# Moving work off VectorE's scans, routing the experts earlier, and sharing the low parts of the weights between GpSimd and VectorE

### Which function is being tuned?

```python
def ssm(hidden, z, ...):                  # Mamba block over ctx (4, 256, 128), 256 channels, 16 states
    x = einsum('ed,bld->bel', in_proj_w, hidden)
    u = silu(causal_conv4(x) + conv_b)
    x_dbl = einsum('ke,bel->bkl', x_proj_w, u)     # dt_lo (8), B (16), C (16)
    delta = softplus(dt_proj_w @ dt_lo + dt_proj_b)
    A = -exp(A_log)
    def step(state, xs):
        state = state * exp(d_t[..., None] * A) + (d_t * u_t)[..., None] * B_t[:, None, :]
        return state, einsum('ben,bn->be', state, C_t)
    y = scan(step) + D * u
    return swapaxes(y * silu(z), 1, 2)

def ffn(h):                                # 1 shared and 8 routed experts, H 256, I 512, top 2
    probs = softmax(h @ wg.T); topw, sel = top_k(probs, 2); topw /= topw.sum()
    out = sum_e swiglu(h, gate_w[e], up_w[e], down_w[e]) * expert_w[:, e]
    return out + swiglu(h, shared...)

x = x + ssm(ctx, layernorm(x), ...)        # x (4, 256, 256)
x = x + ffn(layernorm(x))
```

### What was edited?

It moves work and changes sizes; the result computed is the same.

- Ahead of and in the scans: B's columns (`b_t`) are copied by ScalarE and not by VectorE; the second half of `delta * u` is made by GpSimd from a copy that ScalarE makes; the first half of y is gated and added to x by GpSimd, and its sum is taken by ScalarE. All this was VectorE's.
- The last scan is cut into two halves. GpSimd multiplies the first half by C while VectorE scans the second, and VectorE multiplies only the second.
- The router's logits come ahead of the last product of the shared gate, and VectorE makes all routing weights during expert 0 instead of in the turns of experts 0 and 1.
- Three downs stay plain in place of four (expert 7's is now split). The three are fetched together, behind the first 8 split matrices.
- Five low parts out of 22 are made by VectorE, in the turns of experts 3 to 7; GpSimd makes 17, and starts on them after its last part of the scans. ScalarE makes 3 high parts ahead of the experts in place of 5.

```diff
-PLAIN_DOWNS = (1, 3, 5, 7)
+PLAIN_DOWNS = (1, 3, 5)
-SENT_LATE = 3
 PLAIN = {PLACE[i, DOWN]: n for n, i in enumerate(PLAIN_DOWNS)}
 SPLITS = [n for n in range(MATS) if n not in WHOLE and n not in PLAIN]
 TURN = {n: j for j, n in enumerate(SPLITS)}
-FETCH = sorted(range(MATS), key=lambda n: n + (SENT_LATE - 0.5 if n in PLAIN else 0))
+DVE_LOWS = {3: PLACE[2, DOWN], 4: PLACE[5, UP], 5: PLACE[4, DOWN], 6: PLACE[7, UP], 7: PLACE[6, DOWN]}
+DVE_TURNS = [TURN[DVE_LOWS[i]] for i in sorted(DVE_LOWS)]
+POOL_TURNS = [j for j in range(len(SPLITS)) if j not in DVE_TURNS]
+FETCH = WHOLE + SPLITS[:RAW] + sorted(PLAIN) + SPLITS[RAW:]
-HI_FIRST = 5
+HI_FIRST = 3
+        def wait_low(engine, j):
+
+            if j in DVE_TURNS:
+                engine.wait_ge(dve_lo_done, DVE_TURNS.index(j) + 1)
+            else:
+                engine.wait_ge(w_lo_done, POOL_TURNS.index(j) + 1)
@@ TensorE @@
-                pe.wait_ge(*((part_done, u + 1) if u < len(UNITS) - 1 else (last_part_done, 1)))
+                last = u == len(UNITS) - 1
+                if not last:
+                    pe.wait_ge(part_done, u + 1)
                 for n in range(NG):
+                    if last and n == 0:
+                        pe.wait_ge(last_half_part_done, 1)
+                    if last and n == NG // 2:
+                        pe.wait_ge(last_part_done, 1)
-            pe.wait_ge(scan_done, len(UNITS))
-            keep_warm(3)
-            add_states(len(UNITS) - 1)
...
+            pe.wait_ge(x1_first_done, 1)
             turn_x1(0)
+            pe.wait_ge(last_half_scan_done, 1)
+            keep_warm(2)
+            add_states(len(UNITS) - 1)
             keep_warm(1)
-            pe.wait_ge(gated_y_done, KH)
+            pe.wait_ge(gated_y_done, 1)
             keep_warm(1)
+            pe.wait_ge(mean_done, 1)
             centre(0)
+            pe.wait_ge(x1_done, 1)
             turn_x1(1)
             centre(1)
...
+                    if m == GATE and k == KH - 1:
+                        logits()
...
-                    pe.wait_ge(xc_lo_done, KH)
-                    logits()
@@ ScalarE @@
-                if k == 0:
-                    act.wait_ge(xo_in, 16)
-                    nc.scalar.activation(result[:, :], xo_sb[:, :], ACT.Identity, accum_out=xo_sum[:, :]).then_inc(xo_sum_done, 1)
...
+                if k == 0:
+                    nc.scalar.activation(b_t[:, 0, :], ps_bt[:, 0, :], ACT.Identity, scale=live)
+                    nc.scalar.copy(b_t[:, 1, :], ps_bt[:, 1, :]).then_inc(b_t_done, 1)
...
+                    nc.scalar.mul(u_t1[:, :, :], ps_ut[1], 0.5).then_inc(ut_copied, 1)
+                    act.wait_ge(c_in[GROUPS - 1], 16)
+                    nc.scalar.copy(ps_c, c_all[:, NS - NG // 2:, :].rearrange("p n t -> p (n t)")).then_inc(c_copied, 1)
+                    act.wait_ge(y_done, GROUPS)
                     act.wait_ge(gt_done, 1)
+                    nc.scalar.copy(y0[:, :], ps_y[0][:, 0:P]).then_inc(y0_copied, 1)
-            act.wait_ge(c_in[GROUPS - 1], 16)
-            nc.scalar.copy(ps_c, c_all[:, NS - NG:, :].rearrange("p n t -> p (n t)")).then_inc(c_copied, 1)
+            act.wait_ge(x1_first_done, 1)
+            nc.scalar.activation(result[:, :], xo_sb[:, :], ACT.Identity, accum_out=sum0[:, :]).then_inc(sum0_done, 1)
@@ GpSimd @@
+            def half_of_last_parts():
+                u = len(UNITS) - 1
+                some = NG // 2
+                pool.wait_ge(last_half_scan_done, 1)
+                pool.wait_ge(y_done, u - 1)
+                nc.gpsimd.tensor_tensor(part[u % 2][:, 0:some, :], state[u % RING][:, 0:some, OWN:],
+                                        c_all[:, NS - NG:NS - some, :], ALU.mult).then_inc(last_half_part_done, 1)
+
+            def second_du():
+
+                pool.wait_ge(ut_copied, 1)
+                pool.wait_ge(delta_done, KH)
+                nc.gpsimd.tensor_tensor(du_t[:, 1, :, :], u_t1[:, :, :], delta_t[:, 1, :, :], ALU.mult).then_inc(du1_done, 1)
+
+            def first_of_x1():
+
+                pool.wait_ge(xo_in, 16)
+                pool.wait_ge(y0_copied, 1)
+                pool.wait_ge(gate_t_done, 1)
+                nc.gpsimd.tensor_tensor(y0[:, :], y0[:, :], gate_t[:, 0:P], ALU.mult).then_inc(x1_link, 1)
+                pool.wait_ge(x1_link, 1)
+                nc.gpsimd.tensor_tensor(xo_sb[:, 0:P], y0[:, :], xo_sb[:, 0:P], ALU.add).then_inc(x1_first_done, 1)
...
             parts(0)
+            second_du()
             parts(1)
             z_root()
             parts(2)
             parts(3)
             gate_of_z()
             parts(4)
-            split_lo(0, MAT // 2, 0)
             parts(5)
-            split_lo(0, MAT // 2, MAT // 2).then_inc(w_lo_done, 1)
+            first_of_x1()
             parts(6)
-            for j in range(1, len(SPLITS)):
+            half_of_last_parts()
+            for j in POOL_TURNS:
                 split_lo(j).then_inc(w_lo_done, 1)
@@ VectorE @@
-            dve.wait_ge(abs_done, 1)
-            nc.vector.tensor_scalar(b_t[:, 0, :], ps_bt[:, 0, :], live, None, ALU.mult)
-            nc.vector.tensor_copy(b_t[:, 1, :], ps_bt[:, 1, :]).then_inc(b_t_done, 1)
...
+                some = slice(NG // 2, NG)
+                nc.vector.tensor_tensor(part[u % 2][:, some, :], state[u % RING][:, some, OWN:],
+                                        ps_c.rearrange("p (n t) -> p n t", n=NG // 2), ALU.mult).then_inc(last_part_done, 1)
...
+            def last_scan():
+
+                u = len(UNITS) - 1
+                dve.wait_ge(part_done, u - RING + 1)
+                dve.wait_ge(drive_done, u + 1)
+                dve.wait_ge(half_decay_done, 2)
+                half_scan(u, 0).then_inc(last_half_scan_done, 1)
+                dve.wait_ge(decay_done, u + 1)
+                half_scan(u, 1).then_inc(scan_done, 1)
...
-                    gated_y(0)
-                    dve.wait_ge(gated_y_done, 1)
-                    dve.wait_ge(xo_sum_done, 1)
-                    nc.vector.tensor_scalar(sum0[:, :], y_sum[:, 0:1], xo_sum[:, :], None, ALU.add).then_inc(sum0_done, 1)
...
-                    next(routing, None)
+                    if i == 0:
+                        next(routing)
...
+                    if i == 0:
+                        next(routing, None)
+                if i in DVE_LOWS:
+                    j = TURN[DVE_LOWS[i]]
+                    dve.wait_ge(w_hi_done, j + 1)
+                    nc.vector.tensor_tensor(w_lo[j % SPLIT][:, :], w_raw[j % RAW][:, :], w_hi[j % SPLIT][:, :].bitcast(F32),
+                                            ALU.subtract).then_inc(dve_lo_done, 1)
```

More of the change, by code:

```diff
@@ L174, in build @@
         tanh_z = sb("tanh_z", [P, KH, OWN])
-        xo_sum = sb("xo_sum", [P, 1])
-        y_sum = sb("y_sum", [P, KH])
+        y0 = sb("y0", [P, P])
+        u_t1 = sb("u_t1", [P, BLOCKS, P])
+        y_sum = sb("y_sum", [P, 1])
         sum0 = sb("sum0", [P, 1])
@@ L179, in build @@
         half_scale = sb("half_scale", [P, 1])
-        x1 = sb("x1", [P, H])
         xc_t = sb("xc_t", [P, KH, P])
@@ L199, in build @@
         hid_lo = [sb(f"hid_lo{i}", [P, IC, P], F32R) for i in range(2)]
+        hid_plain = tanh_u[:, :, :].rearrange("p k t -> p (k t)").rearrange("p (c t) -> p c t", c=IC)
         result = sb("result", [P, H])
@@ L215, in build @@
         ps_step = [ps_step_b[:, :, 0:P], bank[7][:, 0:BLOCKS * P].rearrange("p (b c) -> p b c", b=BLOCKS)]
-        ps_c = bank[4]
+        ps_c = bank[4][:, 0:NG // 2 * OWN]
         ps_y = [bank[5], bank[6]]
@@ L219, in build @@
         ps_xct = bank[2:4]
[L220 to L224, removed]
+        ps_logits = bank[7][:, 0:E]
+        ps_shifted = bank[7][:, 32:32 + E]
+        ps_prob = bank[7][:, 64:64 + E]
+        ps_rest = bank[7][:, 96:96 + E]
+        ps_one1 = bank[7][:, 128:128 + E]
         ps_gate = bank[0:2]
@@ L252, in build @@
         half_decay_done, half_drive_done = sem("half_decay_done"), sem("half_drive_done")
+        ut_copied, du1_done = sem("ut_copied"), sem("du1_done")
         decay_done, drive_done, scan_done = sem("decay_done"), sem("drive_done"), sem("scan_done")
-        part_done, last_part_done, y_done = sem("part_done"), sem("last_part_done"), sem("y_done")
+        part_done, y_done = sem("part_done"), sem("y_done")
+        last_half_scan_done, last_half_part_done, last_part_done = sem("last_half_scan_done"), sem("last_half_part_done"), sem("last_part_done")
         zstats_link, zmv_done, zn_link, z_done = sem("zstats_link"), sem("zmv_done"), sem("zn_link"), sem("z_done")
@@ L259, in build @@
         gt_done, gate_t_done = sem("gt_done"), sem("gate_t_done")
-        xo_sum_done, gated_y_done, sum0_done, mean_done = sem("xo_sum_done"), sem("gated_y_done"), sem("sum0_done"), sem("mean_done")
+        y0_copied, x1_link, x1_first_done = sem("y0_copied"), sem("x1_link"), sem("x1_first_done")
+        gated_y_done, sum0_done, mean_done = sem("gated_y_done"), sem("sum0_done"), sem("mean_done")
```

(121 more changed lines are left out.)

6 lines of the change are left out of this document (2 added, 4 removed).

### What does the profiler show before the change?

One profiled execution on the slowest core, in us unless ns is written; L12 is line 12 of the kernel. 1 busy time (PEld: TensorE's weight loads), 2 busy tenths in 40 slices (PEclk: granted clock), 3 DMA queues, 4 the chain that ended last, 5 costly groups with the idle time before them and its releaser, 6 DMA issues.

```text
span 87.3 us, 1281 instructions; the slowest of 8 cores (86.1 to 87.3 us)
## 1 busy us (share of the span) xinstructions
PE 80.0 (92%) x413; PEld 62.4 (71%) x413; DVE 49.5 (57%) x94; ACT 59.6 (68%) x106; POOL 70.7 (81%) x59
## 2 busy tenths in 40 slices
PE   3999797898999999989999499999999999999970
PEld 1368385686888895554688198888888897979960
DVE  2005978999998999865454981806063062606310
ACT  5007899999989979969299998669836773232200
POOL 5004119999789999999989999999999999999600
PEclk9999999999999999999999999999999999999999
DMA  2899910599999995899887699997999910000001
GB/s 38 147 237 295 302 75 4 56 140 220 356 355 317 265 360 135 272 178 255 214 246 221 186 270 266 287 233 265 265 281 270 310 56 0 0 0 0 0 0 60
DMA packets 5366, 16.23 MB, mean 186 GB/s; under 512 B 600, under 2 KB 1256, under 8 KB 5360
## 3 DMA queue, kind: packets, MB, share of 16 engines
q1 hardware_dynamic: 5360, 16.16, 67.0%
HBM read 16.02 MB, written 0.14 MB: 185 GB/s over the span
## 4 chain that ended last, share of the span: by engine, by line
PE 72%; DVE 11%; ACT 7%; POOL 5%; issue 2%; ACTq 0%; DVEq 0%
PE drives L386 13%; PE bank L485 10%; PE drives L485 10%; PE drives L528 8%; PE drives L507 8%; PE drives L312 8%; POOL diag_b L724 5%; PE bank L402 4%; PE bank L499 4%; DVE conv L785 3%; ACT w_hi L555 3%; DVE state L832 3%; PE drives L465 2%; PE bank L465 2%; ACT L567 1%
## 5 line engine op out<-in xcount | busy, mean ns | idle before, releaser
L732 POOL TENSOR_TENSOR w_lo<-w_raw,w_hi 128x1024 fp32r<-128x1024 f32 (+1 forms) x22 | 49.6, 2295 | 0.3 <-ACT w_hi L555 0.3
L555 ACT CAST w_hi<-w_raw 128x1024 fp32r<-128x1024 f32 x21 | 21.6, 1055 | 3.6 <-DMA w_raw<-weights 3.6
L386 PE MATMUL drives<-diag_b,du_t 128*128 128x256 f32 x64 | 15.5, 386 | 0.7 <-POOL diag_b L724 0.3
L970 DVE SCALAR_TENSOR_TENSOR decay<-decay,drives 128x512 f32<-128x512 f32 x9 | 6.2, 686 | 17.2 <-ACT decay L671 17.2
L832 DVE TENSOR_TENSOR_SCAN state<-decay,drives 128x1024 f32<-128x1024 f32 x7 | 15.7, 2278 | 0.3 <-ACT decay L617 0.3
L386 PEld LDWEIGHTS drives<-diag_b,du_t 128*128 128x128 f32 x64 | 11.5, 190 | 3.0 <-issue 1.3
L617 ACT ACTIVATE decay<-bank,a_neg 128x255 f32<-128x255 f32 x32 | 12.1, 487 | 0.0
L724 POOL TENSOR_TENSOR diag_b<-par,b_t 128x512 f32<-128x512 f32 (+1 forms) x10 | 8.3, 873 | 3.3 <-DVE b_t L798 3.3
L312 PE MATMUL drives<-filler 128*128 128x512 bf16 (+1 forms) x23 | 8.1, 483 | 2.1 <-DVE filler L779 1.4
L671 ACT ACTIVATE decay<-drives,half_scale 128x512 f32<-128x512 f32 x9 | 6.2, 691 | 5.2 <-PE drives L485 5.2
L741 POOL TENSOR_TENSOR part<-state,c_all 128x512 f32<-128x512 f32 x7 | 8.9, 1273 | 0.7 <-DMA c_all<-c_wire 0.6
(11 more groups left out here) (133 smaller groups left out, 129.2 us busy)
## 6 DMA issues: line engine op xcount, KB each, us to landing
w_raw<-weights SPq DMA_DIRECT2D x21, 512.0 KB, 7.0
diag_b<-weights SPq DMA_DIRECT2D x4, 512.0 KB, 7.6
w_whole<-weights SPq DMA_DIRECT2D x2, 512.0 KB, 6.8
c_all<-c_wire SPq DMA_DIRECT2D x4, 256.0 KB, 8.3
par<-params SPq DMA_DIRECT2D x1, 262.5 KB, 3.0
xz_sb<-xz SPq DMA_DIRECT2D x1, 256.0 KB, 5.4
xo_sb<-xo SPq DMA_DIRECT2D x1, 128.0 KB, 4.3
out<-result SPq DMA_DIRECT2D x1, 128.0 KB, 1.7
```

What stands on the lines that cost most here:

```text
L386: mm = nc.tensor.matmul(to[:, :, b, :], du_t[:, k, b, :], diag_b[:, b, first:first + some, :], start=(b == 0), stop=True, skip_group_check ...
L555: nc.scalar.copy(w_hi[j % SPLIT][:, :], w_raw[j % RAW][:, :]).then_inc(w_hi_done, 1)
L732: return nc.gpsimd.tensor_tensor(w_lo[j % SPLIT][:, nc_cols], w_raw[j % RAW][:, nc_cols], w_hi[j % SPLIT][:, nc_cols].bitcast(F32), ALU.su ...
```

### How fast was the old version?

| what | value |
|---|---|
| time, median of 3 runs | 89.26 us (89.1 to 89.5) |
| profiled execution, its own time | 89.17 us |
| its span on the slowest core | 87.3 us (all cores 86.1 to 87.3) |
| busy TensorE / VectorE / ScalarE / GpSimd | 80.0 / 49.5 / 59.6 / 70.7 us |
| granted TensorE clock | full in all 40 slices |
| chain that ended last, by engine | TensorE 72%, VectorE 11%, ScalarE 7%, GpSimd 5% |
| first projection by the shared expert's gate begins | 38.67 us |
| first projection of a routed expert begins | 42.55 us |
| last instruction ends | 85.2 us |

### Faster or slower?

Run time went up by 2.5%.

The kernel became slower: 91.54 us (91.19 to 91.65, 4 runs) against 89.28 us, a ratio of 1.0253 (95% interval 1.0215 to 1.0291). The forecast was 86.7 us. Some executions of every kernel here, the one before too, run with a lower granted clock on one die and take some per cent longer; the times compared are those of executions without it, but for the one variant where the text says otherwise.

A forecast was written before the change was run, and what follows sets the result against it. Bounds: the loop of drives, scans and parts up to 38 us, then TensorE almost without pause. 89.26 - 1.1 - 1.28 - 0.3 + 0.2 = 86.8 us; forecast 86.7 us, range 85.7 to 88.0.

The forecast's parts named there:

- The end of the scans: Last scan cut in halves, product half as long, less adding and gating: gating starts near 36.0 us, 1.1 us less.
- the adding of the states: Behind the last scan, TensorE adds two states at the end rather than four, about 0.2 us.
- The routing: Among the experts, TensorE's 1.28 us wait for expert 1's hidden goes whole, with routing finished during expert 0.
- Expert 7's down, split: Expert 7's down costs 1.42 us split and 1.73 us plain: 0.3 us less.
- GpSimd's later start: GpSimd starts low parts near 34.9 us; the seventh, for expert 3's up, is ready near 51.4 us: 0.2 us allowed.
- The step that failed: After expert 3's up, VectorE's five low parts take the pressure off, about 1.4 us each in a 4.7 us turn.
- The forecast's own counter-case: ScalarE's copies delay scan decays, VectorE's and GpSimd's subtractions slow each other: 0.7 us waits in five turns, 89.9 us; slower 0.04.

### Why was the prediction wrong?

**The main cause.** VectorE's five new low parts, subtractions with both operands in SBUF, and GpSimd's low parts do not run at the same time: whichever comes second stands still. With only the second operand of VectorE's five taken from PSUM (the same work on other numbers), the kernel took 88.3 us and not 91.5 us: VectorE's took 1.21 us each (up to 3.47 us in the changed kernel), GpSimd's at most 2.49 us (up to 3.45 us). So the exclusion costs 3.2 us with all that follows from it, more than the whole loss of 2.3 us, and the rest of the change is a gain of 0.8 us (88.3 for 89.2 us of the kernel before beside it). The Trainium skill, page "SBUF — State Buffer", section "SBUF: two separate sides", has the one that starts first hold the shared ports for its whole instruction while the other blocks; the durations agree. Once the standing lasted longer than one instruction: with GpSimd's low parts cut in two instructions each, VectorE stood for about ten of them (14.30 us), and the kernel took 99.6 us.

**The end of the scans: 1.1 us forecast, 0.6 us measured.** The forecast cut the last scan in two, so that GpSimd's half of the product hides behind the second half and TensorE adds only two states at the end. The mechanism held in part (scan by halves, half the product, no gating in between), but the gating of y's second half came at 36.47 and not 36.0 us. The mis-sized term is the adding of the states: TensorE, behind a transpose and two fillers, added all four at 35.83 us in 0.60 us, and not two in about 0.2 us, as GpSimd's half product was ready only at 35.4 us and the fillers then held TensorE until VectorE's half was ready too, at 35.8 us. A further 0.3 us came from a place that no term held: the first routed projection began 0.93 us earlier and the first projection of the shared expert only 0.61 us, as the router's logits moved in among the shared expert's products; that they are the reason is not tested by themselves.

**The routing: 1.28 us forecast, about 1.2 us measured.** TensorE's wait for the hidden of expert 1, made late by the routing weights, was to go whole, and it went. The first routed projection began 0.93 us earlier and the down of expert 0 2.14 us earlier, which leaves 1.2 us for it. Right.

**Expert 7's down, split: 0.3 us.** Right: 1.41 us for 1.73 us.

**GpSimd's later start: 0.2 us allowed.** The forecast feared a late low part for expert 3's up. It came in time; TensorE met its first late one at 57.6 us, that of expert 4's up (0.28 us idle on core 0). The size fits by luck: with VectorE's second operand in PSUM TensorE waited for no low part of GpSimd on any core, so that this wait too comes from the collision, and the later start alone cost nothing.

**The step that failed** was that VectorE's five subtractions take the pressure off GpSimd, at about 1.4 us each, which fits in a turn: the sum put their effect on GpSimd, and GpSimd's on them, at nothing. The 1.4 us were twice the 0.69 us of the product at the end of the scans, and that product reads its second operand from PSUM; it could not show what two operands in SBUF do. Free, the subtraction is even shorter, 1.22 us. But it waited for up to 2.2 us of GpSimd's instruction, and held GpSimd up by about 1 us each time: GpSimd's 17 took 44.9 us, 4.8 us more than 17 x 2.36 us. Two of VectorE's five are of ups that TensorE wants in the same turn. There TensorE waited 0.9 us on five cores (expert 5) and 1.5 to 2.0 us on five (expert 7), while the three cores without the second wait had spans of 85.5 to 85.6 us, below every core before. With only three low parts on VectorE, all of downs, the kernel took 89.1 us, the time of before, though the stretching stayed: collision and place together make the loss.

**The forecast's own counter-case** had ScalarE's added copies delay the scans and the two engines' subtractions slow each other, 0.7 us of waiting in each of five turns, with 89.9 us and a chance of 4% for a slower kernel. The first half did not come (the last scan began at 32.96 us, before at 33.27 us); the second did, as a few longer waits: core 0 of the changed kernel idles 0.28, 0.42 and 1.79 us. Waits fed on themselves: a late low part delays a load, the load holds ScalarE's tanh, the tanh holds VectorE's next low part. No term had the clock: in each of the four runs the slowest core had a mean clock of 0.981, in the profiled one (core 0) by a fall to 1.2 GHz behind its longest wait. There it made a transpose and eight products 1.7 us longer (4.21 for 2.49 us), and such cores were 1.3 to 1.6 us above the next. With filler products ahead of that wait the kernel took 91.25 us; but on its slowest core the fillers cost 1.1 us themselves, so that the clock's share of the 2.3 us is not resolved.

**What the forecast lacks without the collision.** With VectorE's second operand in PSUM the best core had a span of 83.9 us, 2.2 us below before's best (86.1 us), near the 2.5 us forecast; but its slowest had 86.9 us, 0.4 us below before's slowest, as ScalarE's waits for weights reach TensorE on some cores (0.69 us twice). Fetching the three plain downs one by one made that worse (89.3 to 91.5 us for 87.7 to 88.7 us). What spreads the arrival of the weights over the cores was not isolated.

### What carries over to other kernels?

Before an elementwise job moves from GpSimd to VectorE, count its SBUF operands: with two of them against a busy GpSimd, VectorE adds a stream that excluded the other in the traces here, and its duration was anything from its own 1.22 us to 3.47 us, its own and about one GpSimd instruction, and once 14.30 us. Take the estimate of a duration from a row whose operands lie in the same memories. If such work must be shared, give VectorE pieces that are wanted a turn later, and look for one operand that can lie in PSUM. Read stretched durations (shortest, median, longest of one shape) as waits, as the profile shows no idle time before them, and read the gain of a change on every core, since the time is the slowest core's.

### What was not expected of the hardware?

- With GpSimd's instructions at 1.27 us back to back, one subtraction of VectorE lasted 14.30 us and began its work only when GpSimd ran out of work, on all eight cores alike; with 2.35 us instructions none in a kept trace lasted over 3.5 us. Why shorter instructions starve it and longer ones do not stays open.
- The fp32 subtraction of 128x1024 takes VectorE 1.21 us whether its second operand is in SBUF or PSUM, and GpSimd 2.35 us.
- In the variant with all low parts on GpSimd the granted clock stood at 0.81 from 45 us to the end on all eight cores of the profiled run, with no wait of TensorE among the experts; in the other three runs six cores had the same mean of 0.90. A core of the kernel with VectorE's second operand in PSUM, also without a wait but with other numbers in five low parts, kept the full clock (span 83.9 us), and two executions of the kernel before had the mean of 0.90 on two cores; so unbroken work alone does not explain it, and this stays open. The Trainium skill, page "TensorE: Matmul & The Clock Gate", section "Seeing it yourself", names a third state of 13/16 (81.2%) that a current limit sets on a whole die. The level agrees with 0.81; the whole die does not, as in three of the runs cores 2 and 3 kept the full clock while cores 0 and 1 of their die did not.
